# Gathering full tiles of edges in two of three relational layers, tables for it in a stage of their own, and four message buffers in the edge stage

### What is the reference?

```python
h = relu(layernorm(x))
hf = h @ W_in2f
Wij = (ssp(edge_attr @ W_filt1 + b_filt1) @ W_filt2 + b_filt2) * edge_weight[:, None]
agg = segment_sum(hf[dst] * Wij, src)             # idx_j = dst, idx_i = src
x = x + ssp(agg @ W_out1 + b_out1) @ W_out2 + b_out2
h = relu(layernorm(x))
y = h
for i in range(3):                                 # relational layers 0, 1, 2
    seg = dst * 16 + edge_type
    mean = segment_sum(y[src], seg) / clip(count(seg), 1)
    y = einsum('nrd,rdo->no', mean, W[i]) + y @ root[i] + bias[i]
    if i < 2: y = relu(y)
out = x + y
```

### What was edited?

In layers 1 and 2 the gathers go by full tiles of 128 edges (1,664 of them) into a ring of eight groups; the 1,760 places of the walk become pairs of a tile and a block, and a tile that crosses a block border is used by two pairs. ScalarE copies the four tiles of a group of pairs from the ring to a fixed buffer, SyncE counts landed and free groups, GpSimd's loop is written out, and the copy and the store of the next table's parts move in layer 1 from ScalarE and SyncE to VectorE and ScalarE. Layer 0 gathers 1,760 tiles as before, by pairs. The tables of pairs are made in a new stage after the edge stage, which no longer copies them aside. The stage between two layers makes two blocks. The edge stage has four buffers of messages and of positions. The clearing product of a window leaves out the first of its four blocks, which the first product starts. The residual of the end is loaded during layer 2, and GpSimd clears half of the sums. Setup, renamings and the branch for edges that are not sorted are left out here.

```diff
+        RB = 2 * DEEP
+        RT = RB * G
+        LEAD = RB // 2
...
+        s_stored = [sem(f"messages_stored{b}") for b in range(DEEP)]
+        gathered = [[sem(f"rows{n}_gathered{b}") for b in range(RB if n else DEEP)] for n in range(LAYERS)]
...
+            pos = [sb(f"pos{b}", [P, G], I32, c) for b in range(DEEP)]
...
+            msg = [sb(f"msg{b}", [P, G, MSG], c=c) for b in range(DEEP)]
...
+            def by_four(e, step):
+
+                def at(g):
+                    return (g // 2, g % 2, g // DEEP, g % DEEP) if 0 <= g < GROUPS else None
+
+                for g in range(-1, 2 * DEEP):
+                    step(at(g - 1), at(g), at(g + 1))
+                with e.Fori(2, GROUPS // DEEP - 1) as i:
+                    for b in range(DEEP):
+                        step(*((i * 2 + n // 2, n % 2, i + n // DEEP, n % DEEP) for n in (b - 1, b, b + 1)))
+                for g in range(GROUPS - DEEP, GROUPS + 1):
+                    step(at(g - 1), at(g), at(g + 1))
...
-                            wait(e, s_tab, g1 - 1)
...
-                            wait(e, s_msg[h0], i0 * (16 * G))
-                            e.tensor_tensor(msg[h0][:, :, 0:P], ps_w[:, :, :], hcut[h0][:, :, :], ALU.mult).then_inc(s_m, 1)
+                            wait(e, s_stored[b0], r0 * (16 * G))
+                            e.tensor_tensor(msg[b0][:, :, 0:P], ps_w[:, :, :], hcut[h0][:, :, :], ALU.mult).then_inc(s_m, 1)
...
-                            e.tensor_scalar(pos[h0][:, :], posf[h0][:, :], AHEAD, None, ALU.add).then_inc(s_pos, 1)
+                            e.tensor_scalar(pos[b0][:, :], posf[h0][:, :], AHEAD, None, ALU.add).then_inc(s_pos, 1)
...
-                    pipeline(e, HALF_T, step)
+                    by_four(e, step)
...
-                            wait(e, s_msg[h0], i0 * (16 * G))
-                            e.activation(msg[h0][:, :, P:MSG], srcs[h0][:, :, :], ACT.Copy).then_inc(s_src, 1)
+                            wait(e, s_stored[b0], r0 * (16 * G))
+                            e.activation(msg[b0][:, :, P:MSG], srcs[h0][:, :, :], ACT.Copy).then_inc(s_src, 1)
                         if coming:
-                            tiles = bass.ds(g1 * G, G)
-                            e.wait_ge(s_loc, g1 + 1)
-                            e.wait_ge(s_typ, g1 + 1)
-                            e.wait_ge(s_late, g1 + 1)
-                            settle(e)
-                            e.activation(loc[:, tiles], here[h1][:, :], ACT.Copy)
-                            e.activation(row[:, tiles], late[h1][:, :, ROW - WORDS], ACT.Copy)
-                            e.activation(typ[:, tiles], kind[h1][:, :], ACT.Copy).then_inc(s_tab, 1)
...
-                    def group(i, h):
-                        g = 2 * i + h
+                    def group(g, i, b):
...
                             e.indirect_dma_start(
-                                out=msgs, out_offset=bass.IndirectOffsetOnAxis(ap=pos[h][:, k:k + 1], axis=0),
-                                in_=msg[h][:, k, :], in_offset=None, bounds_check=most, oob_is_err=False)\
-                             .then_inc(s_msg[h], 16)
+                                out=msgs, out_offset=bass.IndirectOffsetOnAxis(ap=pos[b][:, k:k + 1], axis=0),
+                                in_=msg[b][:, k, :], in_offset=None, bounds_check=most, oob_is_err=False)\
+                             .then_inc(s_stored[b], 16)
 
                     most = e.to_reg(E - 1)
-                    halves(e, HALF_T, group)
-                    for h in range(2):
-                        e.wait_ge(s_msg[h], HALF_T * 16 * G)
+                    rounds(e, GROUPS, DEEP, group)
...
+        clear(counted[MARK:])
+
+        rowi = sb("rowi", [P, TE], I32)
+        parts = sb("parts", [P, GROUPS, 3], I32)
+        frees = sb("frees", [1, TE // G], I32)
...
+            fields = sb("fields", [P, NCH, P, 4], c=c)
+            ints = sb("ints", [P, 3, NCH, P], I32, c)
+            dstf, rowf, typf = (sb(name, [P, NCH, P], c=c) for name in ("dstf", "rowf", "typf"))
+            hot = sb("hot", [P, NCH, SPAN], c=c)
+            iotat = sb("iotat", [P, T], c=c)
+            tiles = sb("tiles", [P, NCH], c=c)
+            tileof = sb("tileof", [P, T], c=c)
+            tilei = sb("tilei", [P, T], I32, c)
...
+            def pieces(e, field, signal):
+
+                for j in range(T // CH):
+                    clear_window(e, px[j][:, :])
+                    for n in range(NCH):
+                        lo, hi = max(n * P, j * CH), min(n * P + SPAN, (j + 1) * CH)
+                        if lo < hi:
+                            mm = e.matmul(px[j][:, lo - j * CH:hi - j * CH], field[:, n, :], hot[:, n, lo - n * P:hi - n * P],
+                                          start=False, stop=True, skip_group_check=True)
+                    mm.then_inc(signal, 1)
...
+                        for n, a in enumerate((dst, src, edge_type)):
+                            e.dma_start(ints[:, n, 0:NCH - 1, :], a[0:(NCH - 1) * P * P].rearrange("(c t l) -> t c l", t=P, l=P))\
+                             .then_inc(s_in, 16)
...
+                    e.tensor_scalar(past[0:NB, :], iotat[0:NB, :], pcol[0:NB, 0:1], None, ALU.is_ge).then_inc(s_past, 1)
+                    last_of_group = iotat[0:NB, 0:TE].rearrange("p (g k) -> p g k", k=G)[:, :, G - 1]
+                    e.tensor_scalar(done[0:NB, :], last_of_group, tcol[0:NB, 0:1], None, ALU.is_ge).then_inc(s_past, 1)
+                    for j in range(T // CH):
+                        cols = slice(j * CH, (j + 1) * CH)
+                        e.wait_ge(s_blk, j + 1)
+                        then_wait(e.tensor_scalar(blk_d[:, cols], px[j][:, :], float(NB - 1), float(P), ALU.min, ALU.mult))
+                        slot = blk_d[0:32, cols].rearrange("p (g k) -> p g k", k=G)
+                        then_wait(e.tensor_tensor(maps[0:32, cols].rearrange("p (g k) -> p g k", k=G), slot,
+                                                  slot[:, :, 0:1].broadcast_to([32, CH // G, G]), ALU.subtract))
+                        e.tensor_scalar(maps[0:1, cols], px[j][0:1, :], float(NB - 1), float(R), ALU.min, ALU.mult)
+                        e.scalar_tensor_tensor(out=tileof[:, cols], in0=blk_d[:, cols], scalar=-1.0 / P, in1=iotat[:, cols],
+                                               op0=ALU.mult, op1=ALU.add).then_inc(s_used, 1)
+                    e.wait_ge(s_used, T // CH)
+                    for n in range(NCH):
+                        wide = min(SPAN, T - n * P)
+                        ins = e.tensor_scalar(hot[:, n, 0:wide], tileof[:, n * P:n * P + wide], tiles[:, n:n + 1], None, ALU.is_equal)
+                    ins.then_inc(s_hot, 1)
+                    out_of_order = e.value_load(unsorted[0:1, 0:1], min_val=0, max_val=P)
+                    with e.If(out_of_order > 0):
...
+                    then_wait(e.tensor_copy(tilei[:, :], tileof[:, :]))
+                    then_wait(e.tensor_scalar(parts[:, :, 2], tilei[:, :].rearrange("p (g k) -> p g k", k=G)[:, :, G - 1], 2, None,
+                                              ALU.arith_shift_right))
+                    e.tensor_scalar(parts[:, :, 2], parts[:, :, 2], 1.0, None, ALU.add)
+                    then_wait(e.tensor_scalar(tilei[:, :], tilei[:, :], int(math.log2(RT)), None, ALU.arith_shift_right))
+                    then_wait(e.tensor_copy(turns[:, :], tilei[:, :]))
+                    then_wait(e.scalar_tensor_tensor(out=turns[:, :], in0=turns[:, :], scalar=-float(RT), in1=tileof[:, :],
+                                                     op0=ALU.mult, op1=ALU.add))
+                    e.tensor_scalar(maps[32:64, :], turns[32:64, :], float(P), None, ALU.mult)
+                    e.wait_ge(s_free, 1)
+                    then_wait(e.tensor_scalar(freei[:, :], pf[0:1, :], float(G - 1), None, ALU.add))
+                    then_wait(e.tensor_scalar(freei[:, :], freei[:, :], 2, None, ALU.arith_shift_right))
+                    then_wait(e.tensor_copy(freef[:, :], freei[:, :]))
+                    then_wait(e.scalar_tensor_tensor(out=freef[:, :], in0=freef[:, :], scalar=1.0, in1=iotat[0:1, 0:TE // G],
+                                                     op0=ALU.add, op1=ALU.add))
+                    e.tensor_scalar(frees[:, :], freef[:, :], float(GROUPS), None, ALU.min)
+                    for j in range(T // CH):
+                        cols = slice(j * CH, (j + 1) * CH)
+                        e.wait_ge(s_dst, j + 1)
+                        e.tensor_tensor(loc[:, cols], px[j][:, :], blk_d[:, cols], ALU.subtract).then_inc(s_loc, 1)
...
+                    e.wait_ge(s_past, 1)
+                    for j in range(T // CH):
+                        e.matmul(px[j][:, :], onesb[0:NB, :], past[0:NB, j * CH:(j + 1) * CH], start=True, stop=True).then_inc(s_blk, 1)
+                    e.wait_ge(s_past, 2)
```

(183 more changed lines are left out.)

127 lines of the change are left out of this document (110 added, 17 removed).

### What did one profiled run look like?

One profiled execution on the slowest core, in us unless ns is written; L12 is line 12 of the kernel. 1 busy time (PEld: TensorE's weight loads), 2 busy tenths in 40 slices (PEclk: granted clock), 3 DMA queues, 4 the chain that ended last, 5 costly groups with the idle time before them and its releaser, 6 DMA issues. The chain is left out here.

```text
span 10533.4 us, 242324 instructions
## 1 busy us (share of the span) xinstructions
PE 7932.7 (75%) x43300; PEld 5348.9 (51%) x43301; DVE 6449.5 (61%) x19292; ACT 3713.4 (35%) x11494; POOL 6925.3 (66%) x7296
## 2 busy tenths in 40 slices
PE   2688888888899978888888777777777555555555
PEld 2576666666676445555555444444444333333333
DVE  6877787777798577777777633333333333333333
ACT  4688888888200433333333322222222000000000
POOL 3577777777200037777777677777777677777775
PEclk7699999999899987777777777777777555555555
DMA  7533333333477754444444444444444222222223
GB/s 206 151 75 76 75 76 75 75 75 75 116 188 185 281 180 105 105 105 105 105 105 105 104 105 105 105 105 105 105 105 104 70 53 53 53 53 53 53 53 89
DMA packets 1044477, 1083.81 MB, mean 103 GB/s; under 512 B 470715, under 2 KB 801016, under 8 KB 1031603
## 3 DMA queue, kind: packets, MB, share of 16 engines
q0 software_dynamic: 225280, 456.18, 19.7%
q1 hardware_dynamic: 687892, 559.67, 18.0%
q10 hardware_dynamic: 131231, 67.13, 2.6%
HBM read 566.94 MB, written 521.79 MB: 103 GB/s over the span
## 5 line engine op out<-in xcount | busy, mean ns | idle before, releaser
L1866 POOL DMA_INDIRECT got<-relation_products,idx x5280 | 4982.9, 944 | 1729.2 <-issue 1402.9
L1978 PE MATMUL ps_a<-hotw,got 128*128 128x128 f32 x10560 | 2250.6, 380 | 1728.5 <-DMA got<-relation_products,idx 1724.5
L1978 PEld LDWEIGHTS ps_a<-hotw,got 128*128 128x128 f32 x10560 | 1917.9, 273 | 2258.8 <-issue 2258.8
L1170 POOL DMA_INDIRECT messages_by_src_block<-msg,pos x1760 | 1735.9, 986 | 625.3 <-issue 532.5
L1889 DVE TENSOR_TENSOR acc<-acc,ps_a 128x512 f32 x880 | 603.6, 686 | 1543.6 <-PE ps_a L1978 1541.6
L1967 PE MATMUL ps_y<-wl,hT 128*128 x1760 | 1431.9, 908 | 0.0
L1880 DVE TENSOR_SCALAR hotw<-lanes,loc,wgt 128x128 f32<-128x128 f32 x3520 | 1197.0, 402 | 0.1
L1889 DVE TENSOR_TENSOR acc_odd<-acc_odd,ps_a 128x512 f32 x440 | 302.4, 687 | 1336.5 <-PE ps_a L1978 1328.3
L237 PE MATMUL ps_a<-zerob,onesb 1*128 1x512 bf16 x1760 | 839.0, 477 | 90.8 <-issue 63.1
L1809 ACT ACTIVATE idx<-row 128x8 int32 (+1 forms) x666 | 138.3, 208 | 2150.2 <-PE ps_a L1978 2136.1
L1828 ACT ACTIVATE yst<-ps_y 128x512 f32<-128x512 f32 x880 | 525.4, 597 | 790.9 <-PE ps_y L1967 701.2
(11 more groups left out here) (262 smaller groups left out, 13555.2 us busy)
## 6 DMA issues: line engine op xcount, KB each, us to landing
relation_products<-yst SPq DMA_DIRECT2D x880, 256.0 KB
relation_products<-yst SPq DMA_DIRECT2D x100, 1024.0 KB, 4.0
got<-relation_products,idx POOLq DMA_INDIRECT x5280, 2.5
rec<-edges_by_dst_block SPq DMA_DIRECT2D x1760, 33.5 KB
msg<-messages_by_src_block SPq DMA_DIRECT2D x880, 64.5 KB, 2.0
msg<-messages_by_src_block ACTq DMA_DIRECT2D x880, 64.5 KB, 2.0
edges_by_dst_block<-rec SPq DMA_DIRECT2D x103, 536.0 KB, 3.6
messages_by_src_block<-msg,pos POOLq DMA_INDIRECT x1760
```

The lines of the kernel that those rows point to most:

```text
L1170: e.indirect_dma_start(out=msgs, out_offset=bass.IndirectOffsetOnAxis(ap=pos[h][:, k:k + 1], axis=0), in_=msg[h][:, k, :], in_offset=None, ...
L1866: e.indirect_dma_start(out=got[b % DEEP][:, k, :], out_offset=None, in_=yrows, in_offset=bass.IndirectOffsetOnAxis(ap=idx[b // 2][:, at:at ...
L1978: mm = e.matmul(ps_a[h][:, bass.ds(slot[k], P)], got[b][:, k, :], hotw[h][:, k, :], start=False, stop=True, skip_group_check=True)
```

### How long did it take before?

| | |
|---|---|
| median of 3 runs | 10532.3 us (10529.3 to 10532.5) |
| profiled execution | 10535.28 us, span 10533.4 us |
| TensorE matmul busy | 7932.7 us (75%) |
| VectorE busy | 6449.5 us (61%) |
| ScalarE busy | 3713.4 us (35%) |
| GpSimd busy | 6925.3 us (66%) |
| DMA, mean | 103 GB/s |

### What was predicted before the run?

The prediction took GpSimd's gather issue to set the pace in the layers. It summed 10,532 - 242 - 45 - 15 - 15 + 90 + 10 = 10,315 us, with a range of 10,240 to 10,390 us.

### What happened to the run time?

Faster: a run takes 2.3% less time than it did.

The changed kernel took 10,289.27 us (10,287.99 to 10,290.23, 3 runs) against 10,532.3 us: a ratio of 0.9771, 95% interval 0.9753 to 0.9788. That is 243 us less, 26 us under the forecast of 10,315 us and inside its range. The profiled execution has a span of 10,286.3 us, 247.1 us shorter than the span before.

A forecast was written before the change was run, and what follows sets the result against it.

The forecast's parts named there:

- 192 fewer gathers at 242 us: Layers 1 and 2: each loses 96 of 1,760 gathers, priced per instruction at 1.26 us, saving 242 us.
- The forecast's 1.26 us: Layer 1 before: GpSimd issued 1,745 gathers in 2,200 us, one every 1.26 us, taken as the price of a gather.
- almost all idle time before a gather for issue time: Layers: one gather is 0.944 us of work, and almost all idle time before it is issue that no engine ends.
- ScalarE's four copies a group would hide under the gathers: Layers 1 and 2: four copies of about 0.31 us, some 540 us a layer, stay hidden behind 5 us of gathers.
- this danger: Layer 1: a chained group takes 6.2 us, not 4.75; about 640 us more, 10,955 us; chance of slower 0.06.
- The 45 us that two more message buffers were to save in the edge stage: Edge stage scatters: two more buffers win part of 93 us of idle time, counted as 45 us.
- the step behind it: Edge stage: of 625.3 us idle at the scatters, 532.5 us is issue; only the other 93 us can be won.
- The table stage: New stage, overlapping nothing: 20 to 25 full-width VectorE passes and some 50 products in sequence cost an estimated 90 us.
- the shorter clearing of windows: Aggregation alone: saves at most a quarter of 477 ns a window, about 15 us.
- The end, where the residual is loaded early: Closing: the waits for the residual, 20.7 us, give about 15 us.
- the second block made between layers: Between layers: two blocks instead of one add about 10 us.
- layer 0 stayed where it was: Layer 0: keeps its 1,760 gathers and its time.

### Why the prediction held, and which of its terms were off

**The main cause** is the number of gathers that GpSimd issues in layers 1 and 2. The forecast priced 192 fewer gathers at 242 us, because GpSimd set the pace of these layers and each gather cost 1.26 us. The gathers of the two layers took 118.7 and 119.0 us less, 237.7 us of the 243 us that the kernel gained, and 1,664 gathers in 2,077.9 us are 1.249 us each. With 96 gathers into a buffer that nobody reads added to each layer, and all else of the change in place, the layers went back to 2,200.9 us each and the kernel to a ratio of 0.9992 to the kernel before (interval 0.9983 to 1.0002). So no other part of the new layers, ring or written-out loop or moved copies, was worth anything by itself. The forecast's 1.26 us came from a stretch that held the 23 us between two layers; the spacing was 1.248 us before as well. It also took almost all idle time before a gather for issue time, where the row of the gathers has 1,402.9 of 1,729.2 us: of the rest, 121 us are waits at the layers' starts, and everywhere else the idle time was about 0.30 us, whatever the profile named as its end.

**That ScalarE's four copies a group would hide under the gathers** came true, for no gather waited beyond the usual 0.30 us within either layer. They were also cheaper than forecast: 798.3 us busy for 3,520 copies is 399 us a layer, where 540 us were counted, as four copies of 297 ns behind one another take 0.91 us. It was nearer the edge in layer 1 than the forecast sounded. With the copies done twice, 0.9 us more of ScalarE a group, layer 2 lost nothing (2,076.8 us), but layer 1 took 2,458.8 us instead of 2,077.9 us, with GpSimd waiting for the ring to come free. The forecast had named this danger, a chain of landing, staging, product and addition that takes longer than a group's gathers, and put it at 6.2 us a group without a working; the run with doubled copies took 5.59 us. How near the chain is in layer 1 of the changed kernel is not shown, for TensorE's granted clock was lower too in that run, 0.60 of full speed in this layer where it was 0.73.

**The 45 us that two more message buffers were to save in the edge stage** was too much, and the step behind it was wrong. It said that only the 93 us of GpSimd's idle time that the row did not call issue could be won. The timeline shows that 54.1 us of the idle time is the one wait before the first scatter. What went away was booked as issue: pauses of about 1.9 us every 112 scatters with smaller ones behind some of them, 35.4 us beyond the usual 0.30 us, and none of them is left. Against that a scatter took 0.989 us in place of 0.985 us, about 8 us in all, so the scatters took 27.3 us less. What is left of the stage is again count times spacing: 2,279.9 us over 1,760 scatters is 1.295 us each. That the buffers, with the semaphores that came with them, took the pauses away is shown: with two buffers and two semaphores put back the pauses returned and the scatters took 2,327.1 us, with two buffers but the four semaphores of the change shorter pauses stayed and they took 2,303.0 us, against 2,279.9 us; and the kernel before with only GpSimd's loop lengthened kept its pauses and its time (ratio 0.9999). How two buffers make the pauses is not shown. The long ones fall inside a group of scatters, where the program waits for nothing, so they are not waits for a message buffer.

**The table stage**, which makes the tables of pairs, was put at 90 us and cost 54.5 us. The mechanism was right, for no other stage overlaps it, but the term was mis-sized. Its own prices give less than 90 us: 20 to 25 passes of 2.36 us and 50 products of 0.38 us are 66 to 78 us. In the trace VectorE is busy for 33 us, as there were 14 passes over the full width, and the nine of them in one piece took 1.02 to 1.99 us each. TensorE is busy for 29 us, as there were 108 products with the pairs' columns at 0.33 to 0.42 us on average; and the two engines overlap in part. This term and the edge stage's erred in opposite ways, which is why the sum came out 26 us high and not more; that they did is luck.

**The small terms** came near. The aggregation took 23.8 us less where 15 us was put on the shorter clearing of windows; about 17 us of it lies in the stretch of the products, and the rest ahead of them, where GpSimd now clears half of the sums. The end, where the residual is loaded early, took 17.7 us less for a forecast of 15 us, the second block made between layers 8.3 us more for a forecast of 10 us, and layer 0 stayed where it was (+1.4 us). These are read from the two traces and were not tried alone.

### What carries over to other kernels?

Where one engine issues at a fixed spacing from the start of a stage to its end, the stage is count times spacing, and work that goes by partly filled tiles is paid in full; count the instructions first. Before moving work onto an idle engine, ask how long the chain of one step is and not only how busy the engine is: 0.9 us more of ScalarE a group cost nothing in layer 2, and layer 1 took 381 us longer with it. And read idle time that the profile calls issue in a timeline before calling it fixed, as 35 us of it here were pauses that went away with two more buffers and their semaphores.

### What did the runs show of the hardware that was not expected?

With two message buffers the scatters pause in a strict rhythm: every 112th with two semaphores, for 1.8 to 2.1 us, in the kernel before, with two buffers put back, and with GpSimd's loop lengthened alike; every 104th, for about 0.9 us, with two buffers and four semaphores. With four buffers and four semaphores no idle time is over 0.45 us in 1,760 scatters. The profile names no releaser for these pauses. They come before the second scatter of a group of four, where the program waits for no semaphore. What sets the 112 and the 104 stays open.
